# Four score buffers and paired row maxima in a windowed attention and expert kernel

### Which function is being tuned?

```
x   = x + attention(layernorm(x), keys = values = ctx)   # per head, keys with |i - j| <= 64 only
      attention: softmax(q k^T / 4 + mask) v, then @ W_proj^T + b_proj
xn  = layernorm(x)
l   = xn @ Wg;  top 2 of 8 experts, weights = softmax of the two
out = x + sum over the two experts e of  weight * (silu(xn W1[e]) * (xn W3[e])) W2[e]
```

### What was edited?

`masked` and `neg_max` get four buffers, picked by `s % 4`, instead of two. The maxima of both steps of a pair are made one after the other at the even step; the odd step makes none. The wait on the exponentials goes back by two more steps, as the buffers allow. `exps` reads the new buffers. PE's program and POOL's are as they were.

```diff
@@ -112,8 +112,8 @@
         kT = [sb(f"kT{u}", [P, NC, T], F32) for u in range(2)]
         q_raw = [sb(f"q_raw{m}", [P, NC, P], F32) for m in range(2)]
         qT = [sb(f"qT{u}", [P, 2, NC, T], F32) for u in range(2)]
-        masked = [sb(f"masked{g}", [P, 4, SPAN], F32) for g in range(2)]
-        neg_max = [sb(f"neg_max{g}", [P, 4], F32) for g in range(2)]
+        masked = [sb(f"masked{g}", [P, 4, SPAN], F32) for g in range(4)]
+        neg_max = [sb(f"neg_max{g}", [P, 4], F32) for g in range(4)]
         probs = [sb(f"probs{g}", [P, 2, 3, 2, WIN], F32) for g in range(2)]
         probs_T = [sb(f"probs_T{g}", [P, 6, P], F32) for g in range(4)]
         sums = [sb(f"sums{g}", [P, H], F32) for g in range(2)]
@@ -689,8 +689,8 @@
                     h = head_place(s, a)
                     act.wait_ge(S["max_done"], times(4 * n + a + 1))
                     ins = act.activation(probs[g][:, a // 2, 0:keys // WIN, a % 2, :],
-                                         masked[g][:, a, 0:keys].rearrange("p (j c) -> p j c", c=WIN),
-                                         ACT.Exp, scale=-1.0, bias=neg_max[g][:, a:a + 1],
+                                         masked[s % 4][:, a, 0:keys].rearrange("p (j c) -> p j c", c=WIN),
+                                         ACT.Exp, scale=-1.0, bias=neg_max[s % 4][:, a:a + 1],
                                          accum_out=sums[w][:, h:h + 1])
                 ins.then_inc(S["exp_done"], 1)
 
@@ -847,13 +847,13 @@
             def maxes(i, s):
                 g, n, q = s % 2, i * SPT + s, (s // 4) % 2
                 dve.wait_ge(S["scores_done"], times(i * (SPT // 2) + s // 2 + 1))
-                dve.wait_ge(S["exp_done"], times(n - 1))
+                dve.wait_ge(S["exp_done"], times(n - 3))
                 dve.nop().then_inc(S["dve_waited"], 1)
                 for a in range(4):
                     dve.tensor_tensor_reduce(
-                        out=masked[g][:, a, 0:span(q)], in0=ps[:, a, 2 * P * g:2 * P * g + span(q)],
+                        out=masked[s % 4][:, a, 0:span(q)], in0=ps[:, a, 2 * P * g:2 * P * g + span(q)],
                         in1=mask[:, q, 0:span(q)], scale=-1.0, scalar=3e38, op0=ALU.add, op1=ALU.min,
-                        accum_out=neg_max[g][:, a:a + 1]).then_inc(S["max_done"], 1)
+                        accum_out=neg_max[s % 4][:, a:a + 1]).then_inc(S["max_done"], 1)
 
             def copy_ptB(i, s):
                 g, n = s % 4, i * SPT + s
@@ -945,8 +945,9 @@
             dve.wait_ge(S["halves_done"], times(3))
 
             def step(i, s):
-                if i is not None:
+                if i is not None and s % 2 == 0:
                     maxes(i, s)
+                    maxes(i, s + 1)
                 lag_task(i, s, 2, copy_ptB)
                 for lag, task in ((3, copy_rsum_T), (11, copy_logits), (10, copy_xn_T), (4, norm_y), (5, residual),
                                   (2, invert_sums), (5, stats2), (6, norm_x2)):
```

### What did one profiled run look like?

One profiled execution on the slowest core, in us unless ns is written; L12 is line 12 of the kernel. 1 busy time (PEld: TensorE's weight loads), 2 busy tenths in 40 slices (PEclk: granted clock), 3 DMA queues, 4 the chain that ended last, 5 costly groups with the idle time before them and its releaser, 6 DMA issues.

```text
span 595.5 us, 16697 instructions
## 1 busy us (share of the span) xinstructions
PE 533.6 (90%) x5012; PEld 446.4 (75%) x5012; DVE 331.8 (56%) x1154; ACT 309.3 (52%) x869; POOL 286.4 (48%) x257
## 2 busy tenths in 40 slices
PE   5687887887897778999999999999999999999991
PEld 4566666666676677888888888888888888888870
DVE  4678888888876685343545444453443533433442
ACT  3778887788785132235463733634533632333341
POOL 6466666666651126434564654444642662313212
PEclk9889998899889689999999999999999999999996
DMA  6833433233111062611727263162542122112112
GB/s 186 250 82 92 143 95 96 64 93 98 47 29 47 19 216 64 215 26 20 239 36 233 36 233 53 15 236 37 160 108 36 20 37 38 25 32 37 20 19 26
DMA packets 40633, 53.00 MB, mean 89 GB/s; under 512 B 6144, under 2 KB 35200, under 8 KB 40544
## 3 DMA queue, kind: packets, MB, share of 16 engines
q1 hardware_dynamic: 33056, 41.51, 22.9%
q0 software_dynamic: 7488, 10.39, 10.6%
HBM read 41.32 MB, written 10.56 MB: 87 GB/s over the span
## 4 chain that ended last, share of the span: by engine, by line
PE 60%; DVE 4%; issue 1%; ACT 0%; POOLq 0%; DVEq 0%
PE ps L1368 34%; PE ps L1382 12%; PE ps L1384 6%; PE ps L1432 5%; PE ps L1347 1%; PE ps L1288 0%; PE ps L1253 0%; DVE row_hot L1038 0%; PE ps L1239 0%; ACT hT L805 0%; POOLq L49 0%; DVE til_hot L1032 0%; DVE hT L1134 0%; DVE upto L1008 0%; DVE row_f L1036 0%
## 5 line engine op out<-in xcount | busy, mean ns | idle before, releaser
L1368 PE MATMUL ps<-wts,xT 128*128 x896 | 213.9, 394 | 1.4 <-DVE xT L1079 1.1
L1368 PEld LDWEIGHTS ps<-wts,xT 128*128 128x128 f32 x896 | 165.3, 188 | 34.6 <-issue 1.9
L631 POOL DMA_INDIRECT out_dram<-y_out,slot_add x39 | 61.6, 1578 | 156.5 <-DVE y_out L1087 116.4
L1119 DVE TENSOR_TENSOR hidden<-ps,gated 128x512 f32<-128x512 f32 x78 | 53.7, 691 | 107.0 <-PE ps L1368 106.8
L1382 PE MATMUL ps<-wts,hT 128*128 x298 | 109.7, 407 | 3.8 <-DVE hT L1134 3.8
L691 ACT ACTIVATE probs<-masked,neg_max 128x128 f32<-128x128 f32 (+1 forms) x256 | 106.0, 417 | 11.0 <-DVE neg_max L853 11.0
L787 ACT ACTIVATE gated<-ps 128x512 f32<-128x512 f32 x78 | 46.6, 597 | 84.4 <-PE ps L1368 83.8
L1384 PE MATMUL ps<-wts,hT 128*128 x298 | 83.8, 281 | 0.0
L577 POOL TENSOR_TENSOR wts<-raw,wts 128x2048 f32 (+1 forms) x14 | 64.9, 4639 | 32.3 <-DVE wts L1097 20.2
L853 DVE CUSTOM_DVE_ANT_0 masked<-ps,mask 128x128 f32<-128x128 f32 (+1 forms) x256 | 67.7, 319 | 6.5 <-PE ps L1177 3.5
L1382 PEld LDWEIGHTS ps<-wts,hT 128*128 128x128 f32 x298 | 56.0, 188 | 16.2 <-issue 4.6
(11 more groups left out here) (160 smaller groups left out, 717.9 us busy)
## 6 DMA issues: line engine op xcount, KB each, us to landing
raw<-in_L_ffn_W_dram SPq DMA_DIRECT2D x24, 1024.0 KB, 5.4
v_in<-in_ctx_dram SPq DMA_DIRECT2D x16, 256.0 KB, 4.3
k_in<-in_ctx_dram SPq DMA_DIRECT2D x16, 128.0 KB, 2.4
x_in<-in_x_dram SPq DMA_DIRECT2D x16, 64.0 KB, 2.3
x_in<-in_x_dram SPq DMA_DIRECT2D x8, 128.0 KB, 2.1
x_res<-in_x_dram SPq DMA_DIRECT2D x16, 64.0 KB, 2.3
x_res<-in_x_dram SPq DMA_DIRECT2D x8, 128.0 KB, 4.4
out_dram<-x SPq DMA_DIRECT2D x16, 64.0 KB, 3.2
```

The costliest lines, as they stand in the source:

```text
L631: pool.indirect_dma_start(out, bass.IndirectOffsetOnAxis(slot_add[:, t:t + 1], 0), y_out[n][:, :], None, bounds_check=N_TOK + PAD_ROWS - 1 ...
L1119: dve.tensor_tensor(hidden[:, HALF * a:HALF * a + HALF], ps_h[:, 1, a, :], gated[:, HALF * a:HALF * a + HALF], ALU.mult).then_inc(S["hidde ...
L1368: ins = pe.matmul(ps_h[:, m, a, :], xT[n][:, x_part, c, :], w[:, part, c, HALF * a:HALF * a + HALF], start=first or not whole, stop=last)
```

### What were the times without the change?

| | before |
|---|---|
| time, median of 3 runs | 593.82 us |
| profiled execution: own time / span | 597.46 us / 595.5 us |
| busy, whole span: PE / DVE / ACT / POOL | 90% / 56% / 52% / 48% |
| busy, 100 to 150 us: PE / DVE / ACT / POOL | 40.98 / 41.83 / 41.59 / 30.13 of 50 us |
| granted PE clock, 100 to 150 us | 0.96 |
| idle time before `masked` on DVE, whole span | 6.5 us |
| idle time before `probs` on ACT, waiting for `neg_max` | 11.0 us |

### Faster or slower?

Slower: a run takes 2.4% more time than it did.

The change makes the kernel slower: 607.80 us (median of 4 runs, 605.86 to 609.26) against 593.54 us (591.89 to 594.21). The ratio is 1.0242, with a 95% interval of 1.0207 to 1.0278.

A forecast was written before the change was run, and what follows sets the result against it. The prediction took a loop through DVE to pace the attention stage: 13.6 us lost over 14 tiles, less perhaps 2.5 us and a little given back, stated as net 12.5 us, so 606.3 us, range 599.5 to 610.

The forecast's parts named there:

- The main cause: DVE, attention stage: step 3's maxima move from a 2.84 us wait into the packed stretch, lengthening each tile's period by four maxima.
- The size: Attention tiles: 1.10 us more for 192 keys, about 0.84 for 128; seven of each kind, 13.6 us.
- the buffers bring nothing: Extra buffers: they relax a wait that does not end last; no gain was put on them.
- something is given back: Scores banks come free earlier and ACT waits less for maxima: perhaps 2.5 us returned, plus a little in the last tiles.
- the last two tiles: The two tiles lacking the 2.84 us chain: perhaps a little given back there, no figure stated.
- net 12.5 us: Whole kernel: expected net loss, passed on in full since routing follows the attention stage, giving 606.3 us.
- one chain, through the statistics: Attention loop: DVE statistics, POOL normalising, PE turning, DVE's copy; 2.84 us, unchanged in length, with DVE idling more in it.
- ACT's exponentials might set the pace instead: Rival, attention stage: a third of ACT's 11 us waits for maxima gained, about 590 us; faster by over 0.2% given 0.07.

### Why was the prediction right?

The main cause is the one it named. In each tile DVE's fixed program runs from the copy of the turned tile to the layernorm statistics for the next item without much waiting, and from there the way over POOL, which normalises, and PE, which turns, back to that copy took 2.84 us before and 2.83 us after. The change took one set of four maxima, those of step 3, out of these 2.84 us, where DVE waits anyway, and put it into the full stretch ahead of the statistics. The number that shows it: in the unpaired kernel with two buffers, moving only the statistics one set of maxima later gave 607.67 us, against 607.80 us for the change and some 594 us for the kernel before. Pairing only steps 2 and 3 of each tile, which moves the same set, gave 604.73 us, most of the loss; there, at full clock, the period of a tile grew from 9.99 to 10.83 us with 128 keys and from 11.04 to 12.15 us with 192.

The size was right too. It was put at 0.84 us for a tile with 128 keys and 1.10 us with 192, 13.6 us over fourteen tiles. In the changed kernel, in stretches at full clock, the periods are 11.04 us (104.68 to 115.72) and 12.03 us (140.32 to 152.35), that is 1.05 and 0.99 us more than 9.99 and 11.04. Seven times 2.04 us is 14.3 us, and the medians differ by 607.80 - 593.54 = 14.3 us. That the two agree to a tenth is luck: the medians also hold the stretches at a lower clock that both kernels have, and what happens behind the last of these copies. The parts are not as forecast either: with 128 keys 0.2 us of the 1.05 are no maxima but one other operation of DVE, `xn<-x`, which took 0.60 us instead of 0.32.

Point by point:

- That the buffers bring nothing, since the wait that they relax does not end last: right. Four buffers without the pairing took 594.04 us, ratio 1.0027 (0.9987 to 1.0067).
- That something is given back, perhaps 2.5 us, because scores come earlier and ACT waits less for maxima: this term failed. DVE's waits before the maxima did fall from 2.5 to 0.5 us and ACT's from 6.5 to 1.9 us (20 to 165 us), but ACT's waits for turned probabilities rose from 16.1 to 34.5 us. Off the loop that sets the pace, an earlier start is only waited away in another place. Nor did the last two tiles give anything back: from the last copy of a turned tile to the first expert product it took 60.99 us before and 63.24 us after, at granted clocks of 0.87 and 0.84. The net 12.5 us was therefore a little too small. Its sum does not close by itself: 13.6 less 2.5 is 11.1, so only 1.1 us of what was to be given back went into the forecast.
- That one chain, through the statistics, explains it: too narrow, though the time came out right. Two more ways end in the same copy and were lengthened by the change. One goes from DVE's copy of turned probabilities at step 2 over PE's fixed order to the turn; it takes 3.08 us and ended 1.10 us ahead of the other. With the statistics moved ahead of the paired maxima it ended last and the kernel still took 610.91 us; PE's wait for POOL had gone from 13.9 to 1.8 us while its wait for DVE's copies was 22.8 us. A part of that time is PE's clock, granted 0.84 from 30 to 165 us where the changed kernel had 0.93. The other goes from DVE's residual statistics at step 0 over POOL's program. With only steps 0 and 1 paired the 192-key tile took 11.82 us at full clock instead of 11.05, though the kernel's time did not change measurably (ratio 1.0021, 0.9984 to 1.0058); with POOL's products for the scores also moved ahead of its wait that tile took 11.01 us and the kernel 588.11 us, ratio 0.9915 (0.9876 to 0.9955). The ways run side by side, so their costs do not add: at full clock the 192-key tile takes 11.82 us with the first pair, 12.15 with the second and 12.03 with both.
- That ACT's exponentials might set the pace instead, and the change then gain some 4 us: they did not. ACT was relieved of two thirds of its waits for maxima in that stretch, and the time rose.
- Not foreseen was a rival: that eight maxima in a row are themselves the harm. The 588.11 us above were measured with eight in a row at step 0 of every tile, so there they are not; POOL's move was in the same run and was not timed alone. For the eight at step 2 no run shows it by itself, but the 607.67 us, with the whole loss, were measured without any pairing.

What stays open is a proof by taking the cause away at step 2. With the paired maxima behind all other tasks of that step the kernel took 607.02 us, and with only that pair, so placed, 610.03 us; the second trace shows ACT waiting 23.5 us for maxima that come too late. In both a new wait stands in place of the old one, and the granted clock was lower (0.87 and 0.89 from 30 to 165 us, 0.93 in the changed kernel), so their times neither support nor contradict the cause; it rests on the two runs that bring the loss about by one move each.

The order of DVE's program mattered because nothing on that engine passes a waiting instruction: in the trace of the changed kernel DVE stands idle 1.92 us before the copy of the turned tile at 115.72 us, with the next maxima behind it, though PE had made their scores from 113.27 us on, in 0.91 us. The Trainium skill (DVE: scalar operands, raw-bit mode, write accounting and state across instructions, section 5) says that DVE's queue is one in-order queue; the trace agrees.

### What carries over to other kernels?

Where engines with fixed programs wait for each other in a ring, draw the ring: for each long wait find the instruction that starts the chain it ends, and count the work on the waiting engine between the last such wait and that start. Work inside the wait is free as far as it fits, the same work ahead of its start costs its full time in each turn, so moving it is a change of the period even if no engine does more. Before a chain is shortened, look for the others that end in the same instruction: here three lay within about a microsecond. Shortening one of the three alone brought little: 590.62 us with the statistics ahead of the unpaired maxima, ratio 0.9923. Filling an idle engine's wait (POOL's products, with the first pair) brought 588.11 us, ratio 0.9915.

### What did the runs show of the hardware?

The granted clock of PE falls in the attention stage, from 2.4 to 1.2 GHz for some microseconds, and the falls that were looked at come behind waits of PE. In the changed kernel PE waited 1.13 us for the normalised tile at 56.6 us; the windows of its trace (stretch, length, PE busy and count, granted clock, DMA share, GB/s) show what follows:

```profile
56.00:57.00 1.00, 0.39 (x2) 0.85 0.00 0
57.00:58.00 1.00, 1.00 (x6) 0.50 0.43 117
...
60.00:61.00 1.00, 1.00 (x50) 0.95 1.16 220
```

The tile in which this happens took 11.60 us (57.25 to 68.85) instead of the 11.04 us of a tile of the same kind at full clock. Not every such wait brings a fall: the same 1.13 us at 104.23 us brought none, and the clock stayed at 1.00 up to 115.72 us. The same order of work shows how much hangs on it: with four buffers alone the profiled execution was granted 1.00 from 30 to 165 us and had a span of 585.1 us; the kernel before was granted 0.93 there and had 595.5 us. The Trainium skill (TensorE: Matmul & The Clock Gate, Part 1) says that the gate is set by how busy the engine has been recently; the trace agrees in that PE's busy time is 0.39 us in the microsecond in which the clock starts to fall, with the half rate right behind it. Both kernels have such falls, and the granted clock from 30 to 165 us is 0.93 in both profiled executions, so the clock is not the main cause here.
